# Attention and mixture-of-experts layer on one Trainium2 core: shared-expert chunks placed one behind every four routed chunks and multiplied unsplit, and the hand-over between the two stages reordered

## What was changed

Five things are changed together.

1. Shared chunks stand at positions 4, 9, 14 and 19 of the 20 (`is_shared`); `place` maps a position to its chunk of weights. The rings `gated`, `gated_hi`, `gated_lo` are counted by routed chunks alone.
2. A shared chunk is not split: `activate` writes to `gated_shared` (the place of `inv_wide`), `gate_hi` and `gate_lo` leave it out, and `down` is one float32 matmul with `w2_kept`, the weights as loaded. Their split in the last attention batch (one piece of five) is gone.
3. `scale_out` stands ahead of the rope products and the maxima in its period, behind `stack_lo`, instead of behind the maxima.
4. For the last attention batch, the reciprocals of pairs 0 to 5 are taken in period 14 (`inverse_soon`), stored, and those of four pairs loaded there. After the last period pairs 0 and 1 are scaled before the reciprocals of pairs 6 and 7 are taken, and the others are placed between the first hidden chunks. Expert batch 1 is normalised in periods 13 and 15 of the last attention batch.
5. The routing tables: from `turn` to `match` or `pick` each step comes one chunk later for batches 2 and up (`turn` at -4 instead of -5, logits at -2 instead of -3); for batch 1 it begins at chunk 0 instead of 2 and its weights are transposed at 7 instead of 8.

```diff
-    ROUTER_AT = {... "norm3": -8, "turn": -5, "split": -5, "logits": -3, "shift": -2, "exp": -1, "top": 1, "match": 2, "pick": 2, "weigh": 3, ...}
-    ROUTER_FIRST = {"rstd": 0, "stats": 0, "norm0": 0, ... "norm3": 1, "turn": 2, "split": 3, "logits": 4, ... "turn_weights": 8, "copy": 9}
+    ROUTER_AT = {... "norm3": -8, "turn": -4, "split": -4, "logits": -2, "shift": -1, "exp": 0, "top": 2, "match": 2, "pick": 3, "weigh": 3, ...}
+    ROUTER_FIRST = {"rstd": None, ... "norm3": None, "turn": 0, "split": 1, "logits": 2, "shift": 2, "exp": 3, "top": 4, "match": 4,
+                    "pick": 5, "weigh": 5, "turn_weights": 7, "copy": 7}
...
+    def is_shared(c):
+        return c % SHARE == SHARE - 1          # SHARE = CHUNKS // SC = 5
+    def place(c):
+        return EC + c // SHARE if is_shared(c) else c - c // SHARE
+    def nth_routed(b, c):
+        return b.const * EC + place(c)
...
         def gate_lo(b, c):
+            if is_shared(c):
+                return
...
         def activate(b, c):
-            if c >= EC:
-                act.wait_ge(gated_lo_done, g - GATED + 1)
-                dst = gated[:, g % GATED, :]
+            if is_shared(c):
+                if g >= CHUNKS:
+                    act.wait_ge(down_done, g - CHUNKS + 1)
+                dst = gated_shared[:, c // SHARE, :]
...
         def down(b, c):
+            if is_shared(c):
+                pe.wait_ge(activated, chunk(b, c) + 1)
+                mm(out, w2_kept[:, c // SHARE * D:(c // SHARE + 1) * D], gated_shared[:, c // SHARE, :], start=False, stop=(c == CHUNKS - 1)).then_inc(down_done, 1)
+                return
...
         # VectorE, slot(b)
                 if b > 0 and r == INVERSE:
                     inverse(b - 1)
+                if b > 0 and SCALE <= r < SCALE + PAIRS:
+                    scale_out(b - 1, r - SCALE)
...
                     maxima(2 * (t + AHEAD) + 1)
-                if b > 0 and SCALE <= r < SCALE + PAIRS:
-                    scale_out(b - 1, r - SCALE)
...
         # VectorE, ahead(r): B_STATS, B_NORM = 13, 15; I_FIRST, SOON = 14, 6
+            if r == B_STATS:
+                norm_xe(Batch(1))
+            if r == I_FIRST:
+                inverse_soon(NB - 1)
+            if r == B_NORM:
+                for t in range(TT):
+                    norm_xe_out(Batch(1), t)
...
         # VectorE, behind the last period
         residual(NB - 2)
+        for pair in range(2):
+            scale_out(NB - 1, pair)
         inverse(NB - 1)
         for c in range(EARLY):
             weigh_hidden(Batch(0), c)
-        for pair in range(PAIRS):
+            if c % 2 == 1:
+                scale_out(NB - 1, 2 + c // 2)
+        for pair in range(4, PAIRS):
             scale_out(NB - 1, pair)
...
         # SyncE, slot of the last batch, ahead of store_first_rows
+                load_x1(Batch(1))
+                sp.wait_ge(inv_soon, 1)
+                store_inverse(NB - 1, 0, SOON)
+                sp.wait_ge(inv_stored, 4 * 16 * NB)
+                for pair in range(INV_RING):
+                    load_inverse(NB - 1, pair)
```

More of the change, by code:

```diff
@@ L61, in layer_program @@
     CHUNKS = EC + SC
+    SHARE = CHUNKS // SC
     LEAD = 7
@@ L151, in layer_program @@
     WIDE_EARLY = 4
-    w1_hi, w1_lo, w2_hi, w2_lo, wide_first = over(
+    w1_hi, w1_lo, w2_hi, w2_lo, ye_both, wide_first = over(
         at_k0,
@@ L176, in layer_program @@
         ("weight_t0", [P, S], F32R))
-    weight_t1, weight_split, logits, expo, chosen, weights, ye_t, xe_again = over(
+    weight_t1, weight_split, logits, expo, chosen, weights, w2_kept, xe_again = over(
         at_work,
@@ L442, in chunk, with down_of @@
         return b.const * CHUNKS + c
+    def is_shared(c):
[4 more added lines that the diff above has]
+        return b.const * EC + place(c)
+    def down_of(n):
+        return n // EC * CHUNKS + n % EC + n % EC // (SHARE - 1) + 1
     def wide(k):
@@ L452, in routed_until @@
     def routed_until(g):
-        return EC * (g // CHUNKS) + min(g % CHUNKS + 1, EC)
+        return EC * (g // CHUNKS) + place(g % CHUNKS) + 1
     @block.sync
@@ L894, in _ @@
         act.wait_ge(set_dve2, 1)
+        for pair in range(2):
+            out_hi(NB - 1, pair)
         for c in range(EARLY):
             activate(Batch(0), c)
-        for pair in range(PAIRS):
+            if c % 2 == 1:
+                out_hi(NB - 1, 2 + c // 2)
+        for pair in range(4, PAIRS):
             out_hi(NB - 1, pair)
@@ L1094, in weigh_hidden @@
         def weigh_hidden(b, c):
-            g = chunk(b, c)
+            if is_shared(c):
+                return
+            g, n = chunk(b, c), nth_routed(b, c)
             dve.wait_ge(activated, g + 1)
-            if g >= GATED:
-                dve.wait_ge(gated_lo_done, g - GATED + 1)
-            dve.wait_ge(wide_loaded[c], 16 * (b.const + 1))
-            nc.vector.tensor_tensor(gated[:, g % GATED, :], ps_hidden[g % HIDDEN], wide(c), ALU.mult).then_inc(weighted, 1)
+            if n >= GATED:
+                dve.wait_ge(gated_lo_done, n - GATED + 1)
+            dve.wait_ge(wide_loaded[place(c)], 16 * (b.const + 1))
+            nc.vector.tensor_tensor(gated[:, n % GATED, :], ps_hidden[g % HIDDEN], wide(place(c)), ALU.mult).then_inc(weighted, 1)
         def copy_ye(b):
@@ L1522, in up @@
                 pe.wait_ge(split_dve, b.nth(1, 1))
-            if g >= HIDDEN and (g - HIDDEN) % CHUNKS < EC:
+            if g >= HIDDEN and not is_shared((g - HIDDEN) % CHUNKS):
                 pe.wait_ge(weighted, routed_until(g - HIDDEN))
@@ L1526, in up @@
                 pe.wait_ge(activated, g - HIDDEN + 1)
-            cols = slice(c * P, (c + 1) * P)
+            cols = slice(place(c) * P, (place(c) + 1) * P)
             out = ps_hidden[g % HIDDEN]
```

109 lines of the change are left out of this document (64 added, 45 removed).

## The computation

```python
x = x + layernorm(attention(layernorm(x)))   # 16 heads of 64, 4 key/value heads, rank-8 additions, rope
x = x + layernorm(ffn(layernorm(x)))
# ffn, per token:
probs = softmax(xf @ router_w + router_b)                  # 64 experts
tw, ti = top_k(probs, 8); tw = tw / sum(tw)
routed = sum over e of  cw[e] * (silu(xf @ w1[e] + b1[e]) @ w2[e] + b2[e])     # hidden 32
shared = sum over 2 of  silu(xf @ sw1 + sb1) @ sw2 + sb2                       # hidden 256
return routed + shared
```

## Where the time went without the edit

| | |
|---|---|
| time before, median of 3 runs | 2379.03 us (2377.93 to 2381.86) |
| the profiled execution's own time | 2380.55 us |
| its span, first to last instruction | 2378.8 us |
| mean granted TensorE clock | 0.982 |
| TensorE busy | 2220.9 us (93%) |
| GpSimd busy | 1878.8 us (79%) |
| VectorE busy | 1712.2 us (72%) |
| ScalarE busy | 1269.3 us (53%) |

### Profiler output for the unedited kernel

How to read it: one execution, slowest core, us unless ns; L and a number is a source line. 1 busy time by engine, 2 the same in 40 slices (tenths; PEclk the granted TensorE clock), 3 DMA queues, 4 the chain that set the end, 5 groups by cost and what they waited for, 6 DMA issues and landing times.

```text
span 2378.8 us, 36045 instructions
## 1 busy us (share of the span) xinstructions
PE 2220.9 (93%) x13126; PEld 1308.2 (55%) x13126; DVE 1712.2 (72%) x2762; ACT 1269.3 (53%) x1835; POOL 1878.8 (79%) x1350
## 2 busy tenths in 40 slices
PE   5999999999999999999999999999986899999998
PEld 3445555555555555555555555555443677777776
DVE  7566767776777767776777777677684688888885
ACT  2344444444444444444444444444434687788876
POOL 3578887878787888878787888878675688988888
PEclk8999999999999999999999999999997899999999
DMA  1001011010102011010101020110305477656764
GB/s 47 1 5 45 17 38 32 23 37 19 45 10 54 11 44 32 23 32 23 41 14 45 10 54 14 41 28 23 80 18 137 100 180 173 155 156 168 186 164 120
DMA packets 123244, 145.38 MB, mean 61 GB/s; under 512 B 10758, under 2 KB 69172, under 8 KB 123068
## 3 DMA queue, kind: packets, MB, share of 16 engines
q1 hardware_dynamic: 121276, 141.72, 23.3%
q10 hardware_dynamic: 1792, 1.36, 0.2%
HBM read 122.07 MB, written 20.97 MB: 60 GB/s over the span
## 4 chain that ended last, share of the span: by engine, by line
PE 61%; DVE 15%; ACT 8%; issue 7%; POOL 7%; DMA 1%; DVEq 0%; SPq 0%; POOLq 0%; ACTq 0%
PE ps_out L1416 17%; ACT probs L747 8%; PE ps_pair L1375 6%; POOL gated_lo L671 5%; PE ps_pair L1398 5%; PE ps_prep L1359 4%; PE ps_pair L1404 3%; PE ps_pair L1400 3%; PE ps_pair L1402 3%; DVE neg_max L981 3%; DVE o_t L993 3%; PE ps_sum L1428 2%; PE ps_post L1470 2%; PE ps_prep L1352 2%; PE ps_prep L1469 2%
## 5 line engine op out<-in xcount | busy, mean ns | idle before, releaser
L981 DVE TENSOR_REDUCE neg_max<-ps_pair 128x2 f32<-128x1024 f32 x512 | 614.3, 1219 | 274.6 <-PE ps_pair L1375 274.4
L747 ACT ACTIVATE probs<-ps_pair 128x1024 f32<-128x1024 f32 x512 | 497.8, 1024 | 195.0 <-PE ps_pair L1404 194.1
L1416 PE MATMUL ps_out<-probs,v_sb 128*64 128x512 f32 x2048 | 497.5, 607 | 0.0
L671 POOL TENSOR_TENSOR gated_lo<-gated,gated_hi 128x512 fp32r<-128x512 f32 x320 | 419.7, 1343 | 81.7 <-ACT gated_hi L808 73.2
L659 POOL TENSOR_TENSOR probs_sum<-probs_sum,probs 128x1024 f32<-128x1024 f32 x128 | 304.6, 2380 | 146.0 <-ACT probs L747 146.0
L655 POOL TENSOR_TENSOR probs_sum<-probs 128x1024 f32<-128x1024 f32 x128 | 304.0, 2375 | 111.9 <-ACT probs L747 111.8
L664 POOL TENSOR_TENSOR probs_sum<-probs_sum,probs 128x1024 f32<-128x1024 f32 x128 | 319.2, 2494 | 9.8
L757 ACT ACTIVATE o_t<-ps_out 128x512 f32<-128x512 f32 x128 | 76.5, 598 | 327.7 <-PE ps_out L1416 327.7
L1416 PEld LDWEIGHTS ps_out<-probs,v_sb 128*64 128x64 f32 x2048 | 124.6, 136 | 215.7 <-issue 215.3
L1375 PE MATMUL ps_pair<-k_pair,q_block 64*128 64x512 f32 x1024 | 214.9, 463 | 26.7 <-ACT probs L747 19.5
L1398 PE MATMUL ps_pair<-q_block,k_pair 64*128 64x512 f32 x1024 | 229.0, 444 | 6.1 <-DVE neg_max L981 6.1
(11 more groups left out here) (215 smaller groups left out, 4516.1 us busy)
## 6 DMA issues: line engine op xcount, KB each, us to landing
wide_rest<-routing_weights SPq DMA_DIRECT2D x192, 256.0 KB, 7.0
inv_wide<-inverse_sums SPq DMA_DIRECT2D x128, 256.0 KB, 3.4
wide_first<-routing_weights SPq DMA_DIRECT2D x64, 256.0 KB, 3.9
routing_weights<-weight_rows SPq DMA_DIRECT2D x16, 512.0 KB, 4.2
x_in<-in_L_attn_x_dram SPq DMA_DIRECT2D x16, 256.0 KB, 3.1
inverse_sums<-inv_sum SPq DMA_DIRECT2D x64, 64.0 KB
x_again<-in_L_attn_x_dram SPq DMA_DIRECT2D x16, 256.0 KB, 3.7
x_after_attention<-y_t SPq DMA_DIRECT2D x16, 256.0 KB, 2.4
```

The lines of the kernel that those rows point to most:

```text
L671: nc.gpsimd.tensor_tensor(gated_lo[:, g % SPLITS, :], gated[:, g % GATED, :], gated_hi[:, g % SPLITS, :].bitcast(F32), ALU.subtract).then_ ...
L747: nc.scalar.activation(probs[:, s % 4, :, :], ps_pair[s % 2][:], ACT.Exp).then_inc(exp_done, 1)
L981: nc.vector.reduce_max(neg_max[:, group % 2, qt, pair % GP:P:HD], ps_pair[i][:], AX_X, negate=True).then_inc(max_done, 1)
L1416: last = mm(ps_out[HD * j:HD * j + HD, :], v_sb[b % 2][:, kt, kv * HD:(kv + 1) * HD], probs[:, s % 4, j, :], start=(kt == 0), stop=(kt == ...
```

## Expected

TensorE, busy 93% of the span, was taken to set the pace. The terms -24 - 8 - 10 + 3 = -39 us, applied to the median of 2379.03 us, gave 2340 us, with a range of 2314 to 2364.

## Measured

Faster: a run takes 1.8% less time than it did.

| | before | after |
|---|---|---|
| median | 2378.48 us (2377.18 to 2381.86, 4 runs) | 2335.84 us (2334.26 to 2339.13, 4 runs) |
| the profiled execution's own time | 2380.55 us | 2334.93 us |
| its span | 2378.8 us | 2333.1 us |
| mean granted TensorE clock | 0.982 | 0.985 |

The ratio is 0.9817, with a 95% interval of 0.9805 to 0.983: 42.6 us faster by the medians. The forecast was 2340 us with a range of 2314 to 2364. The two spans differ by 45.7 us, and I cut both at the same matmuls of the traces to see where they lie. The first row is not a part of the change: in the other kernels' traces the same stretch took 62.1 to 65.8 us. Expert batch 0 is not steady either: where its order is the one after, it took 43.7 to 46.8 us. The mean of attention batches 1 to 14 came within 0.02 us of 106.71 in every kernel with the moved scaling.

The account below looks back on a forecast made before the run.

Parts of the forecast that it names:

- Part 1: Attention batches 1 to 14: scale_out ahead of the maxima removes two stack_lo waits, -24 us, bounds -25.9 and -12.
- slower rival: Attention joint periods 6 to 10: the moved scaling delays the maxima and scores, up to 2424 us; chance 0.04.
- Part 2: Hand-over from attention to experts: early reciprocals and loads bring the first projection sooner, -8 us, bounds -11 and -3.
- 10.8 less 1.4 less 1 to 2: Hand-over: the store and load chain saved, less two scalings, less normalising of batch 1; taken as -8 us.
- Part 3: Expert batch 0: waits of 6.12 and 7.03 us go or shrink, clock recovers, -10 us, bounds -17 and -5.
- 4 of the 7 us: Expert batch 0: the share of the 7.03 us wait for batch 1's routing weights counted as won.
- The 2 us for the clock: Expert batch 0: matmuls at the lower clock level after long waits go with the waits, some 2 us won.
- rival of a late routing of batch 1: Expert batch 0: batch 1's weights come as late as before, gain near 0 instead of -10, 2350 us; chance 0.12.
- Part 4: Later expert batches: float32 down +1.85 us, fewer waits -1.66, so +0.2 us a batch, +3 us for 14 batches.
- lower bound of -1.2 a batch: Later expert batches: the best case per batch in us, with cheap float32 matmuls and no waits left.
- cheap float32 and no waits: Later expert batches: 0.95 us a float32 matmul and all waits gone, -1.36 us a batch, 2318 us; chance 0.14.
- TensorE pays in full: Later expert batches: the waits stay because VectorE makes them, +1.85 us a batch, 2363 us; chance 0.15.

Follow-up runs that it names:

- e5: The changed kernel with the old routing table back for batches 2 and up, all else kept: 2325.52 us, 0.9764 of the kernel before.
- e9: The changed kernel with unsplit shared chunks together at positions 16 to 19 and the old routing table for batches 2 and up: 2343.71 us, 0.9852.
- e7: The kernel before with shared chunks at positions 4, 9, 14 and 19, still split, nothing else changed: 2385.12 us, 1.0023.
- e3: The changed kernel with the four unsplit shared chunks together at positions 16 to 19, changed routing tables kept: 2361.62 us, 0.9926.
- e6: The changed kernel with logits to weigh one more chunk later for batches 2 and up, turn still at -4: 2371.30 us, 0.9961.

## Review

### Why the prediction came out near, and which step failed

**Part 1** (-24, measured -20.2): the mechanism is shown by the row and by two runs. Both waits went; the term was too large by 3.8 us, because 0.4 us a batch came back as waits for `probs`. The slower rival is refuted: 0.30 us of VectorE's cover was still left.

**Part 2** (-8, measured -6.1; 3 to 5 by the run that undoes it): right in kind, and too large in the term "10.8 less 1.4 less 1 to 2". TensorE's wait ahead of the first projection was 7.41 us, so no shortening of VectorE's chain could win it more. That wait went whole, but only 5.17 us came of it: TensorE's first hidden chunk began 4.10 us behind the start of the last row sums instead of 2.56, and the twelve matmuls of the four chunks took 5.26 us at a granted clock of 0.50, where they had taken 4.40 at 0.61. The pairs kept their pace in the mean, 1.95 us for 1.89. From the last row sums to expert batch 0 are 27.95 us instead of 32.08, so 4.1 of the 6.1 us lie in the hand-over; the other 2.0 lie in the last attention batch, where I had 0, and no run says whence they come.

**Part 3** (-10, measured -8.6; by the other traces -8 to -11): the 6.12 us went as said. "4 of the 7 us" was 2.0, and 1.17 us for the tokens' low part came. The 2 us for the clock fit the trace: TensorE's busy time fell by 1.33 us although four float32 matmuls add some 0.65, which leaves -2.0 as an estimate; no run separates it. With expert batch 0 between 43.7 and 46.8 us from kernel to kernel, an agreement within 1.4 us says little. The rival of a late routing of batch 1 (part 3 near 0) did not come.

**Part 4** (+3, measured -8.3): this step failed, in sign. The mis-sized term is the price of a float32 matmul: I took 1.15 us, nearest to the isolated row, and it is 0.82 to 0.87, below my lower bound of 0.95. The row of 0.86 us in the earlier trace rows, which I had set aside as a special case of two alike in a row, was the whole price, and the 0.19 us more to a record of another kind were not a cost of the float32 matmul among these. At 0.85 the price is +0.65 us a batch instead of +1.85. The waits went from 2.41 to 1.13 us in batches 1 to 12 where I had 0.75 left, and all that is left is `xe_lo`, as said. +0.65 - 1.28 is -0.63 a batch. Measured are -0.89 in these twelve (33.27 to 32.38). Some of the difference is what a wait costs beyond its length: the matmul behind the 0.50 us wait in the earlier trace rows took 0.33 us to the next start instead of 0.23, and two such waits are gone. Batches 13 and 14 together took 2.4 us more than before, which brings the mean to -0.59. In batch 13 the wait was longest, 1.81 us:

```profile
2265.42 1.07 PE L1569 MATMUL ps_prep<-router_sb,xe_t 128*128 128x64 f32 x8 [1.81 <-DVE xe_lo L1080]
```

Right behind it the granted clock fell, to 0.55 in the mean from 2266.33 to 2270.00 us, the lower of its two levels for most of it, and batch 14 began at that: its first matmul, at 2269.10 us, took 0.43 us to the next start instead of 0.23. Batch 14 routes nothing: it took 28.68 us before, without any such wait, so it had none to lose and pays for the float32 matmuls in full. I had given it the -1.66 us of the others. The rule of four passes in the Trainium skill (FP8 and Floating Point Precision, TensorE Precision Notes), which I weighed at 0.91 us, was nearer than my number. The lower bound of -1.2 a batch does not come out of its own terms either: 1.05 - 2.41 is -1.36, as in the rival.

A second claim of this part was wrong without showing in the sum: that the later turn helps against the wait for `x_norm`. The unsplit form took it without the later turn (e5, e9), and the later turn and split cost 10 us. Nothing in my working allowed that part 5 of the change could cost time.

So the total was off by only 4 us against the median (2340 against 2335.84), and that is in part luck. By the stretches, part 4 was 11.3 us too pessimistic and the three other parts together 7.1 us too optimistic; another 2.7 us were gained in stretches that I had put at nothing, 2.4 of them in one that varies by run. The rival "cheap float32 and no waits" (2318) was right that the price is low, lower even than its 0.95, and half right on the waits. "TensorE pays in full" (2363) was wrong on both: two of the three waits went.

Of the signs that I had named for a right forecast these came: no wait at `stack_lo` in the joint periods, the first projection in time, GpSimd near 23 us. These did not: an attention batch became 1.45 us shorter and not 1.7 to 1.85, expert batch 0 took 46.03 us and not 44, an expert batch 32.35 us and not 32.5 or more. Two of the signs for a wrong one came, a float32 matmul near 0.9 us and several us (5.01) at the transposed weights of batch 1.

### What to carry to other kernels

A change made of several parts can win as a whole and still hold a part that loses: undo each one alone, the harmless looking ones (a table moved by one chunk) too. Two parts that give nothing singly can give something together, here the spacing and the form of the shared chunks, so a single-part test that shows nothing does not yet clear a part. To price an instruction, measure from its start to the start of the second one behind it, or double it; its record's length and the gap to the next record both mislead.

### What the runs showed of the hardware

A float32 matmul of 128x128 on 512 columns costs 0.82 to 0.87 us between fp32r ones of 0.2285 us. It shows as one row of two records, 1.02 us in length, and the next matmul's record begins 0.46 us behind its start and is stretched to 0.80. Going from one form to the other costs nothing that can be seen: two in a row take 1.72 us, one takes 0.87.

VectorE's normalising of 128x128 took 0.33 us in the median in attention and 1.33 in the experts, beside a GpSimd busy for 28.60 of 33.27 us; it took 0.54 us beside one busy for 23.40 of 32.20. How much work GpSimd has does not settle it: with all 20 `gate_lo` a batch, but the shared chunks spaced, the median was 0.89 us (e7), and with 16 of them it was 0.34 us in e3:

```profile
L956 DVE TENSOR_SCALAR x_norm<-x_in,mean_var,rstd x40: 332/338/1327, 1971.3 to 2283.8; 128x128 f32<-128x128 f32 x40
```

and 0.83 us in e6. That it counts whether the instruction falls beside one of GpSimd's is the likely reading and not shown; the longest stayed at 1.33 to 1.46 us in all of these kernels, about one `gate_lo`.
